# A gated delta rule block with its triangular inverse cut in two halves and run beside a neighbour block's

**Trace summary.** One profiled execution on the slowest core, in us unless ns is written; L12 is line 12 of the kernel. 1 busy time (PEld: TensorE's weight loads), 2 busy tenths in 40 slices (PEclk: granted clock), 3 DMA queues, 4 the chain that ended last, 5 costly groups with the idle time before them and its releaser, 6 DMA issues. The chain is left out here.

```text
span 4098.5 us, 133743 instructions
## 1 busy us (share of the span) xinstructions
PE 3317.7 (81%) x52406; PEld 2612.1 (64%) x52406; DVE 2321.8 (57%) x5082; ACT 2107.1 (51%) x6030; POOL 1487.5 (36%) x2496
## 2 busy tenths in 40 slices
PE   4788888888888888888888888888888888885593
PEld 3666666666666666666666666666666666664272
DVE  4555555555555555555555555555556555555724
ACT  3555555555555555555555555555555555554111
POOL 3233333333333333333333333333333333333054
PEclk8899999999999999999999999999999999997755
DMA  2110111101111111111111111011111111110175
GB/s 55 25 36 24 31 36 24 36 25 33 28 33 27 36 24 31 36 24 36 26 32 28 34 27 36 24 31 36 24 36 26 31 28 34 26 36 16 41 191 162
DMA packets 128581, 156.57 MB, mean 38 GB/s; under 512 B 15908, under 2 KB 120452, under 8 KB 128004
## 3 DMA queue, kind: packets, MB, share of 16 engines
q1 hardware_dynamic: 122920, 147.95, 15.2%
q0 software_dynamic: 5632, 8.26, 1.1%
HBM read 137.99 MB, written 18.15 MB: 38 GB/s over the span
## 5 line engine op out<-in xcount | busy, mean ns | idle before, releaser
L907 DVE SCALAR_TENSOR_TENSOR conv<-raw,conv_w,conv 128x256 f32<-128x256 f32 x1560 | 643.2, 481 | 434.5 <-ACT conv L776 434.5
L816 ACT COPY rounds<-pair_bank 128x384 f32<-128x384 f32 (+1 forms) x1290 | 521.0, 454 | 360.5 <-PE pair_bank L596 360.5
L596 PE MATMUL pair_bank<-rounds,plus_one 64*64 64x64 f32 x10320 | 308.3, 235 | 435.7 <-DVE plus_one L963 422.6
L596 PEld LDWEIGHTS pair_bank<-rounds,plus_one 64*64 64x64 f32 x10320 | 236.3, 138 | 518.0 <-issue 518.0
L1089 POOL TENSOR_TENSOR rn<-ssq,pow_half 128x4 f32<-128x4 f32 x130 | 130.9, 1007 | 1193.1 <-DVE ssq L936 1193.1
L527 PE MATMUL bank<-xT,w_proj 128*128 (+1 forms) x2080 | 531.6, 389 | 18.7 <-DMA w_proj<-in_w_proj 18.7
L596 PEld LDWEIGHTS pair_bank<-rounds 64*64 64x64 f32 x18576 | 331.0, 134 | 168.9 <-issue 153.4
L596 PE MATMUL pair_bank<-rounds 64*64 64x64 f32 x18576 | 419.6, 225 | 3.2 <-ACT rounds L816 3.2
L687 PE MATMUL bank<-w_out,gated 128*128 128x256 f32 x1024 | 419.8, 551 | 0.0
L802 ACT ACTIVATE vb<-bank,v_scale 128x128 f32<-128x128 f32 x516 | 161.3, 364 | 492.8 <-PE bank L561 489.7
L527 PEld LDWEIGHTS bank<-xT,w_proj 128*128 128x128 f32 x2080 | 367.9, 192 | 62.8 <-issue 19.0
(11 more groups left out here) (282 smaller groups left out, 6497.9 us busy)
## 6 DMA issues: line engine op xcount, KB each, us to landing
g_blk<-g_rows SPq DMA_DIRECT2D x262, 192.0 KB, 4.3
e_blk<-e_rows SPq DMA_DIRECT2D x260, 128.0 KB, 4.2
w_gate_up<-in_w_gate_up SPq DMA_DIRECT2D x64, 192.0 KB, 3.5
w_proj<-in_w_proj SPq DMA_DIRECT2D x17, 512.0 KB, 4.0
table<-zeros_wide SPq DMA_DIRECT2D x32, 264.0 KB, 5.6
part<-table SPq DMA_DIRECT2D x16, 512.0 KB, 8.7
w_down<-in_w_down SPq DMA_DIRECT2D x32, 192.0 KB, 4.3
w_z<-in_w_proj SPq DMA_DIRECT2D x17, 256.0 KB, 3.1
```

The costliest lines, as they stand in the source:

```text
L596: return te.matmul(rounds_out[u_half(o), b, u, out], left(b, u, u_half(h)), right(b, u, u_half(h)), start=True, stop=True)
L816: mm = a.copy(rounds[:, i % 2, b, :, what], rounds_out[:, b, :, what])
L907: v.scalar_tensor_tensor(out=conv[:, t], in0=raw[:, t, :, w:w + BLK], scalar=conv_w[:, t, w:w + 1], in1=conv[:, t], op0=ALU.mult, op1=ALU. ...
```

**Timings so far.**

- time, median of 3 runs: 4091.37 us (4082.11 to 4094.56)
- profiled execution: its time / its span: 4100.48 us / 4098.5 us
- mean granted TensorE clock: 0.907
- TensorE busy: 3317.7 us (81%), 52,406 matmuls
- VectorE busy: 2321.8 us (57%)
- ScalarE busy: 2107.1 us (51%)
- GpSimd busy: 1487.5 us (36%)

**Computes.**

```python
mixed = jax.nn.silu(conv)                      # q, k, v: projected, convolved over 4 taps
q, k = (l2n(q), l2n(k))
...
A = -(jnp.einsum('bhnid,bhnjd->bhnij', k_beta, kc) * decay) * strict
Tm = jax.scipy.linalg.solve_triangular(eye - A, jnp.broadcast_to(eye, A.shape), lower=True, unit_diagonal=True)
u = jnp.einsum('bhnij,bhnjv->bhniv', Tm, v_beta)
kcd = jnp.einsum('bhnij,bhnjd->bhnid', Tm, k_beta * jnp.exp(gc)[..., None])
...
def step(St, inp):
    q_i, k_i, u_i, kcd_i, dec_i, g_i = inp
    attn = jnp.einsum('bhid,bhjd->bhij', q_i, k_i) * dec_i
    v_new = u_i - jnp.einsum('bhid,bhdv->bhiv', kcd_i, St)
    inter = jnp.einsum('bhid,bhdv->bhiv', q_i * jnp.exp(g_i)[..., None], St)
    out_i = inter + jnp.einsum('bhij,bhjv->bhiv', attn, v_new)
    g_last = g_i[..., -1]
    St_new = St * jnp.exp(g_last)[..., None, None] + jnp.einsum('bhid,bhiv->bhdv', k_i * jnp.exp(g_last[..., None] - g_i)[..., None], v_new)
    return (St_new, out_i)
...
normed = core * jax.lax.rsqrt(var + EPS) * norm_w * jax.nn.silu(zr)
return jnp.einsum('bsv,hv->bsh', normed.reshape(Bs, Ss, VAL_DIM), W_out)
```

**Change tried.** One pass of the loop now works on four blocks. It projects block n+3, forms gram, L, attention and rounds 1 and 2 of block n+2, rounds 3 to 6 and the crossing of block n+1, and corner, values, attention, state and output of block n. TensorE waits for results of the inverse in five places of a pass: rounds 3 (with the corner of n), 4, 5 (with the turned U of n+2), 6 (with round 1 of n+2), and the crossing (with round 2 of n+2). The buffers of rounds, ones, keys and scales are doubled or taken fourfold, and PSUM regions are laid out so that both blocks' results have room. ScalarE takes all copies of the inverse (the first diagonal half and the corner were VectorE's). The first three passes, which fill the pipe, leave out the parts of blocks that do not exist. TensorE's loop holds four blocks in place of two; the others hold eight, a head pair.

```diff
...
-        cross_psum = pair_bank[:, :, 0:2 * C].rearrange("p w (u x) -> p w u x", u=2)
-        corner_psum = pair_bank[:, :, 0:2 * C].rearrange("p b (u x) -> p b u x", u=2)
+        lp_out = pair_bank[:, :, 0:4 * C].rearrange("p b (u w x) -> p b u w x", u=2, w=2)
+        turned_out = pair_bank[:, 0, 4 * C:].rearrange("p (b u x) -> p b u x", b=B, u=2)
+        tail_out = pair_bank[:, :, 6 * C:].rearrange("p b (u x) -> p b u x", u=2)
...
-        kq = sb("kq", [P, 2, 2, B, BLK])
+        kq = sb("kq", [P, 4, 2, B, BLK])
...
+        rounds = sb("rounds", [P, 2, 2, B, 2, 4, C])
+        plus_one = sb("plus_one", [P, 2, B, 2, C])
...
         def per_pair(eng, body):
+            for n in range(-3, 0):
+                body(-1, n % NB, n)
             with eng.Fori(0, pairs) as pair:
-                with eng.Fori(0, NB // 2 - 1) as r2:
-                    for odd in range(2):
-                        body(pair, 2 * r2 + odd, pair * NB + 2 * r2 + odd, odd, False, False)
-                body(pair, NB - 2, pair * NB + NB - 2, 0, True, False)
-                body(pair, NB - 1, pair * NB + NB - 1, 1, True, True)
+                for rr in range(NB):
+                    body(pair, rr, pair * NB + rr)
...
-            def a_round(m, i):
+                            mm = te.matmul(turned_out[h, b, u], rounds[h, v, 0, b, u, L_], k.ident[h, h], start=True, stop=True)
+                if at_start(m):
+                    mm.then_inc(s["u_turned"], 1)
+            def a_round(m, v, i):
                 w = (i - 1) % 2
-                this = in_register(pe, m + 1)
-                ready()
-                pe.wait_ge(s["u_out" if i == 1 else f"copied_{i - 1}"], this)
                 def product(out, left, right):
                     def one(b, u, d):
                         h = (d + (i - 1) * b) % 2
                         o = (h + b) % 2
-                        return te.matmul(rounds_out[u_half(o), b, u, out], left(b, u, u_half(h)), right(b, u, u_half(h)), start=True, stop=True)
+                        return te.matmul(out(b, u, u_half(o)), left(b, u, u_half(h)), right(b, u, u_half(h)), start=True, stop=True)
                     return units(one)
-                at = lambda what: lambda b, u, h: rounds[h, w, b, u, what]
+                at = lambda what: lambda b, u, h: rounds[h, v, w, b, u, what]
+                plus = lambda b, u, h: plus_one[h, v, b, u]
                 if i < 5:
-                    product(U_, at(L_), at(U_))
+                    into = lambda what: lambda b, u, h: rounds_out[h, b, u, what]
+                    product(into(U_), at(L_), at(U_))
+                elif i == 5:
+                    into = lambda what: lambda b, u, h: lp_out[h, b, u, what - L_]
+                else:
+                    into = lambda what: lambda b, u, h: tail_out[h, b, u]
                 if i < 6:
-                    product(L_, at(U_), at(L_))
+                    product(into(L_), at(U_), at(L_))
+                mm = product(into(PROD), plus, (lambda b, u, h: k.ident_half[h]) if i == 1 else at(PROD))
+                if i < 6:
+                    mm.then_inc(s[f"round_{i}"], 1)
...
+            def cross(m, v):
+                for u in range(2):
+                    for b in range(B):
+                        te.matmul(tail_out[u_half(b), b, u], inv[u_half(0), v, u, b, u_half(0)], k.ident[u_half(0), u_half(0)], start=True, stop=True)
+                        te.matmul(tail_out[u_half(b), 1 - b, u], rounds[u_half(1), v, 0, b, u, L21], inv[u_half(1), v, u, b, u_half(1)],
+                                       start=True, stop=True)
+            def corner(m):
+                for u in range(2):
+                    for b in range(B):
+                        te.matmul(tail_out[u_half(0), b, u], crossed_sb[u_half(b), b, u], crossed_sb[u_half(b), 1 - b, u], start=True, stop=True)
+            def ones_added(m, i):
...
+            def body(n, j):
+                m1, m2, m3 = n + 1, n + 2, n + 3
+                has0, has1, has2 = (begun(n, by) for by in range(3))
+                q1, q2, v0, v1 = (j + 1) % 4, (j + 2) % 4, j % 2, (j + 1) % 2
+                project_k(m3)
+                if has1:
+                    turn(m1, q1, v1, 0)
+                project_q(m3)
+                if has1:
+                    ones_added(m1, 3)
+                if has0:
+                    corner(n)
+                if has1:
+                    a_round(m1, v1, 3)
+                if has2:
+                    gram(m2, q2)
+                    sum_squares(m2)
+                if has0:
+                    values(n, v0)
+                    read_queries(n, v0)
+                    attend(n, j)
+                if has1:
+                    project_z0(m1)
+                    ones_added(m1, 4)
+                    a_round(m1, v1, 4)
+                    project_z1(m1)
+                if has0:
+                    grow(n, v0)
+                if has1:
+                    ones_added(m1, 5)
+                elif has2:
+                    pe.wait_ge(s["l_ready"], m2 + 1)
+                if has2:
+                    turn_u(m2, v0)
+                if has1:
+                    a_round(m1, v1, 5)
+                project_v0(m3)
+                if has0:
+                    turn_core(n)
+                project_v1(m3)
+                if has1:
+                    ones_added(m1, 6)
+                    a_round(m1, v1, 6)
+                elif has2:
+                    pe.wait_ge(s["u_out"], m2 + 1)
+                    pe.wait_ge(s["one_1"], m2 + 1)
+                if has2:
+                    a_round(m2, v0, 1)
+                if has1:
+                    read_keys(m1, q1)
+                if has0:
+                    project_out(n, 0)
+                if has1:
+                    turn(m1, q1, v1, 1)
+                if has0:
+                    project_out(n, 1)
+                if has2:
+                    ones_added(m2, 2)
+                if has1:
+                    cross(m1, v1)
+                if has2:
+                    a_round(m2, v0, 2)
...
-            def body(n, odd):
-                m, q, slot = n + 1, 1 - odd, odd
-                rr2, pair2 = (n + 2) % NB, (n + 2) // NB
-                rr1, pair1 = (n + 1) % NB, (n + 1) // NB
-                gram(m, q)
-                read_keys(n, slot)
-                turn(m, q, 0)
-                pe.wait_ge(s["w_in"], 16 * pair2 + 16)
-                pe.wait_ge(s["z_ready"], n + 1)
-                project(rr2, K_, 0, 0)
-                turn_u(m)
-                values(n, slot)
-                project(rr2, Q_, 0, 1, "projected_kq")
-                a_round(m, 1)
-                read_queries(n, slot)
-                attend(n, slot)
-                a_round(m, 2)
-                grow(n, slot)
-                turn(m, q, 1)
-                a_round(m, 3)
-                pe.wait_ge(s["ssq_out"], n + 2)
-                project(rr2, V_, 1, 0)
-                project(rr2, V_ + 1, 1, 1, "projected_v")
-                a_round(m, 4)
-                pe.wait_ge(s["w_z_in"], 16 * pair1 + 16)
-                pe.wait_ge(s["raw_kq"], n + 3)
-                project(rr1, Z_, 0, 0)
-                project(rr1, Z_ + 1, 0, 1, "projected_z")
-                a_round(m, 5)
-                sum_squares(n + 2)
-                turn_core(n)
-                a_round(m, 6)
-                project_out(n, 0)
-                cross(m, q)
-                project_out(n, 1)
-                corner(m)
-            with nc.Fori(0, pairs * NB // 2, engines=[mybir.EngineType.PE], hint_back_edge=True) as two:
-                for odd in range(2):
-                    body(2 * two + odd, odd)
+            for n in range(-3, 0):
+                body(n, n % 4)
+            with nc.Fori(0, pairs * NB // 4, engines=[mybir.EngineType.PE], hint_back_edge=True) as four:
+                for j in range(4):
+                    body(4 * four + j, j)
...
+            def take_diagonal(m, v):
+                act.wait_ge(s["round_1"], m + 2)
+                for h in (u_half(1), u_half(0)):
+                    a.copy(inv[h, v, :, :, h].rearrange("p u b x -> p b u x"), tail_out[h])
+            def take_corner(m, v):
+                act.wait_ge(s["round_3"], m + 2)
+                a.copy(inv[u_half(0), v, :, :, u_half(1)].rearrange("p u b x -> p b u x"), tail_out[u_half(0)]).then_inc(s["corner_out"], 1)
             def take_cross(m):
-                act.wait_ge(s["crossed"], m + 1)
-                a.copy(crossed_sb[:], cross_psum).then_inc(s["cross_out"], 1)
-            def take_values(n):
-                act.wait_ge(s["vt_done"], n + 1)
+                act.wait_ge(s["round_2"], m + 2)
+                a.copy(crossed_sb[:], tail_out)
...
-            def body(pair, rr, n, odd, crossing, last):
-                m, q = n + 1, 1 - odd
-                token_major(m, q, 0)
-                take_u(m)
-                take_values(n)
-                if crossing and not last:
```

(231 more changed lines are left out.)

449 lines of the change are left out of this document (194 added, 255 removed).

**Outcome.** Faster: a run takes 10.4% less time than it did.

| | before | after |
|---|---|---|
| time, median of 3 runs | 4091.37 us | 3665.34 us (3654.87 to 3667.77) |
| profiled execution: its time / its span | 4100.48 / 4098.5 us | 3667.77 / 3666.0 us |
| mean granted TensorE clock | 0.907 | 0.890 |
| TensorE busy | 3317.7 us (81%) | 3045.7 us (83%) |
| VectorE busy | 2321.8 us (57%) | 2493.6 us (68%) |

The changed kernel takes 0.8957 of the time before, with a 95% interval of 0.8921 to 0.8992: 426 us less. The forecast was 561 us less.

A forecast was written before the change was run, and what follows sets the result against it. TensorE, the busiest engine, was taken to bound the blocks: 22.4 + 1.2 + 0.2 = 23.8 us each, 4.5 less; times 128 is 576 us, about 15 given back: 3,530 us, range 3,370 to 3,720.

The forecast's parts named there:

- Products at full clock: TensorE's work in a block: 24.1 us busy before, estimated at about 22.4 at full clock; the change removes no product.
- Idle time: TensorE's waits for added ones and right-hand side, 4.2 us a block before, covered by other products down to 1.2 us.
- Clock: TensorE's granted clock, mean 0.94 before, lost at output projection and crossing of halves; 0.2 us a block of loss left.
- Ends of the kernel: Outside the steady blocks: the third block of filling and the emptied pipe cost about 15 us back.
- ring of waits across three blocks: Fixed orders of ScalarE and VectorE close a ring of waits: 29.5 us a block, 4,260 us; chance of slower 0.05.

**Why the prediction was right, and which of its terms were off.**

The forecast was 3,530 us in a range of 3,370 to 3,720; the measured 3665.34 us lies in it, 135 us above the middle. The way in which the gain comes about was seen rightly in its main part, the waits. That the number came out so close is in part luck: a saving that the forecast put at nothing made up for two losses that it did not see.

**The main cause of the gain is that other blocks' products now stand between the steps of the inverse, so that TensorE no longer waits for them.** Before, TensorE waited for ones and for the right-hand side for 4.1 us a block; after, of the five returns that are left four cost no wait at all, and a block takes 25.0 us, not 28.3. Blocks at the same clock show it best. Three blocks of the kernel before, in a row, each from one growth of the state to the next, at granted clocks of 0.88, 1.00 and 0.94 (us, busy time of PE, PEld, DVE, ACT and POOL, clock, DMA share, GB/s):

```profile
1041.48:1070.11 28.63, 25.26 (x404) 19.87 (x399) 15.91 (x37) 15.69 (x45) 10.17 (x19) 0.88 0.08 23
1070.11:1098.19 28.08, 22.50 (x404) 18.14 (x398) 17.14 (x37) 15.69 (x45) 10.30 (x19) 1.00 0.14 23
1098.19:1126.06 27.87, 24.07 (x405) 18.95 (x399) 15.72 (x37) 15.69 (x45) 10.30 (x19) 0.94 0.08 24
```

At full clock TensorE was busy for 2.8 us less than at 0.88 and the block was only 0.6 us shorter, and longer than the one at 0.94: the returns set its length, not TensorE's work, and a faster TensorE waited longer. In the kernel after, a block at full clock takes 22.32 us and TensorE is busy for 20.05 of them. So at the same clock a block is 5.8 us shorter: 3.3 us are idle time (5.6 to 2.3) and 2.5 us busy time. The loop's stall and the slower clock take 2.7 us of this back, 25.0 us on average in place of 22.3.

Three runs test the cause. With the products between round 4 and the turned U moved ahead of round 4, a wait of 1.7 us a block appeared in that place; the time rose by 58 us only (3723.63 us), as the next wait shrank and the clock rose. With the joining of a round's products under one wait done alone in the kernel before, the kernel took 4235.53 us where 4101.06 was measured beside it: that part is no gain by itself. And with TensorE's loop cut to two blocks and GpSimd's two wide operations out of it, the kernel took 3095.83 us, a block 20.3 us, and TensorE was busy for 98% of that.

**The sum was 22.4 (products at full clock) + 1.2 (idle) + 0.2 (clock) = 23.8 us a block. All three terms were off, and partly made up for each other.**

- Products at full clock, forecast 22.4 us: right for the kernel before (22.50 in the block above) and 20.05 in the kernel after; over 46 blocks with the loop of two blocks, at a granted clock of 1.00, 20.1. The forecast took busy time as fixed. But products that follow each other without a stop overlap in part: before, a round's first 32 products took 0.69 us and its last 16, behind the wait, 0.46; joined in the changed kernel, all 48 take 0.88. Joining alone took a block at full clock from 22.50 to 21.87 us. The other 1.8 us came with the rest of the change. That they are the stops that vanished was not shown: with one wait a block more, behind round 4, a block at full clock was still busy for 19.90 us only.
- Idle time, forecast 1.2 us: measured 3.2. The forecast looked at the slack of ScalarE and VectorE, 12 us a block, and saw enough. 0.9 us is a stall that no row of before could show: TensorE's loop was doubled to four blocks and its instructions are fetched anew in each pass. The instruction queue moved 7.50 MB, and 0.25 MB before; with two blocks in the loop it moved 0.26 MB and the kernel took 3291.13 us. The other 2.3 us is the wait ahead of round 6. It is VectorE held up by GpSimd: two steps of the convolution, 0.48 us each when undisturbed (and each of the 426 of the kernel before), took 3.64 us and ended 0.29 us after GpSimd's wide operation. With that operation and its neighbour cut to one column the wait was gone and the time 3271.16 us, in one run.
- Clock, forecast a loss of 0.2 us, in place of 1.7 before: measured 21.8 - 20.1 = 1.7. The mean granted clock of the blocks did not rise from 0.94, it fell to 0.92. The forecast was right that it falls behind stretches in which TensorE does little; it did not see that two such stretches would remain, one of 2.3 us in each block and one of 3.7 us in each fourth. With the second cut to 0.5 us in each second block and the first at 1.3 us the granted clock was 1.00. Nor was the clock a gain to be had by itself before: most of what it took there was hidden in the waits (28.63 us a block at 0.88, 28.08 at 1.00).
- Ends of the kernel: forecast 15 us more for filling the pipe. 3,665 less 128 x 25.0 is 465 us, against 469 before. A block's length is known to about 0.1 us here, 13 us in 128 blocks, so a cost of that size can be neither seen nor ruled out.

128 x (25.0 - 23.8) is 154 us, less about 20 at the ends: the 135 us by which the forecast was short.

The feared ring of waits across three blocks, which would have made the kernel slower, did not close. A part of it is there, though: what sets the time of round 6 is the order of VectorE's work for three blocks.

**Two losses are left in the changed kernel, about equally large, and they overlap.** Halving TensorE's loop to two blocks gave 374 us, almost as much as the change itself (426 us); leaving out GpSimd's two wide operations gave 394; both together gave 570 and not 768. The stalled blocks are longer than their neighbours by about 190 us in all (32 x 5.9); the remainder of the 374 is the clock, whose mean rose from 0.92 to 1.00, and a wait ahead of round 6 of 1.3 us in place of 2.3. Why the latter shortened is open; the addition of ones took 444 ns in place of 577.

On the fetching the Trainium skill, "Runtime: NRT & Kernel Launch", section "Instruction fetch mechanics", gives TensorE an instruction memory of 128 KiB, refilled in blocks of 16 KiB. It says that a taken branch whose target is not in the current window of two such blocks forces a fetch before execution can go on. For the loop of four blocks the trace agrees: TensorE stalls at the start of each pass, and the instruction queue moved 2.28 MB in ten passes, 228 KB a pass. An estimate from the Trainium skill's 128 KiB: the instructions of four blocks of the kernel, 228 KB, do not fit in it, and those of two, half as much or 114 KB, do. For the loop of two blocks the trace differs from what the Trainium skill says of the window: the queue moved 0.26 MB in the whole run, so no pass fetched its instructions again, though the branch goes back over far more than two times 16 KiB. The measurement decides; what the 0.5 us are for which TensorE still stands at each pass is open.

On the two engines the Trainium skill, "SBUF — State Buffer", section "SBUF: two separate sides", says that VectorE and GpSimd share one pair of ports, which whichever starts first holds for its whole instruction, where VectorE's operation has two inputs in SBUF and GpSimd's reads SBUF. The trace agrees for the convolution, which reads two tiles of SBUF: its two steps took 1.69 and 2.03 us, and each ended 0.29 us after one of GpSimd's wide operations. The addition of ones reads two tiles as well; its mean was 577 ns, and 436 with the wide operations left out.

**What to carry to other kernels.**

When waits are covered by laying more blocks into a loop, count what the longer body does besides: whether its instructions are still held from pass to pass (read the instruction queue's bytes on the profile's page), and which wide GpSimd operations now run beside VectorE's two-input operations on the path. Compare blocks at the same granted clock: where a block at full clock is as long as one at a lower, the waits set the pace, and a higher clock brings nothing until they are covered. TensorE's busy time need not stay fixed when the order of its products changes. And losses that were measured one by one need not add up. Busy shares and slack of the other engines do not show either loss; a step that takes 862 ns in one place and 477 in another does.

**What the runs showed of the hardware that was not expected.**

- A loop of four blocks on TensorE, 228 KB of instructions, stalls for 3.7 us a pass and runs the next products at 1.2 GHz: the four products of a projection took 2.07 us in place of 1.13. The pass of two blocks stalls for 0.5 us. With the waits for VectorE gone the loop of four blocks stalled a second time in each pass, for 0.4 to 2.8 us.
- VectorE's operation of 0.48 us took up to 2.0 us beside two wide GpSimd operations in a row. TensorE's wait behind it was 2.3 us in the changed kernel, 1.3 with TensorE's loop of two blocks and 1.7 with the products behind round 4 moved ahead of it, although VectorE and GpSimd did the same work in all three.
- A wait of 2.3 us did not always bring the clock down: in the first block of the pass shown it stayed at 1.00, in the next two its mean was 0.93.
- In the kernel before, a block took 28.08 us at a granted clock of 1.00 and 28.63 at 0.88: the slower clock was paid for almost wholly by shorter waits.
